# A residual convolution and mixture kernel: order of the first aggregations, zero products on TensorE, and ScalarE's load order

### Which function is being tuned?

```python
# first layer: grouped convolution (4 groups, 9 taps) plus a per-sample constant
ctx = cond @ c_weight.T                                  # 128 x 64
x = x + conv1d(x, weight, pad=4, groups=4) + ctx[:, :, None] + bias[None, :, None]
# second layer: a 64x64 matrix per sample, mixed from 8 experts
h = gelu(cond @ W0 + b0); h = gelu(h @ W1 + b1)
att = softmax(h @ W2 + b2)                               # 128 x 8
agg_w = einsum('bk,koi->boi', att, weight)               # 128 x 64 x 64
agg_b = att @ bias_k
x = x + einsum('boi,bih->boh', agg_w, x) + agg_b[:, :, None]
```

### Which lines change?

`still` is a 128x512 region of zeros in the output buffer, filled by GpSimd. TensorE multiplies zeros by zeros (`keep_on`, 256 columns per product, result in a PSUM bank that the convolution later starts afresh): 4 products ahead of the network, 3 ahead of the attention's transposition, 2 behind it and 7 behind the first aggregation. Of the four aggregations one now stands ahead of the first convolution group, and one ahead of each of the other three groups. The product with the constants moves behind the fourth group. ScalarE's queue loads the second half of the positions first, in every load, and its load of the third block is issued after the second eviction pair instead of after the fourth.

```diff
+        still = zout[:, 3, 0:BANK]
...
+            nc.gpsimd.memset(still, 0.0).then_inc(stilled, 1)
             nc.gpsimd.memset(warm[:], 0.0).then_inc(zeroed, 1)
...
# ScalarE, load(u, slot)
-                for i in range(2):
+                for i in (1, 0):
                     for t in range(2):
                         act.dma_start(*x_piece(slot, u, i, 1, t)).then_inc(x_in[slot], 16)
...
             for a in range(CH):
                 gather(a, 0)
                 gather(a, 1)
-            load(2, 0)
+                if a == 1:
+                    load(2, 0)
...
+            def keep_on(n):
+
+                for _ in range(n):
+                    nc.tensor.matmul(yps[:, 3 * BANK:3 * BANK + BANK // 2], still[:, 0:P], still[:, 0:BANK // 2],
+                                     start=True, stop=True)
+
+            pe.wait_ge(stilled, 1)
+            keep_on(4)
             pe.wait_ge(mlp_in, 16)
...
+            keep_on(3)
             pe.wait_ge(soft, 3)
             nc.tensor.matmul(sps[:, 0:NS], att[:].rearrange("p o e -> p (o e)"), eye,
                              start=True, stop=True).then_inc(mm, 1)
+            keep_on(2)
             pe.wait_ge(beta_made, 2)
             pe.wait_ge(soft, 4)
             pe.wait_ge(mix_eye, CH)
             aggregate(0)
-            aggregate(1)
-            aggregate(2)
+            keep_on(7)
             pe.wait_ge(w_sum, 1)
             conv(0, 0, 0)
+            aggregate(1)
+            conv(0, 0, 1)
+            aggregate(2)
+            conv(0, 0, 2)
             aggregate(3)
-            conv(0, 0, 1)
+            conv(0, 0, 3)
             pe.wait_ge(agg_out, 2 * CH)
             pe.wait_ge(const_eye, 1)
             nc.tensor.matmul(gps, beta[:], consts, start=True, stop=True).then_inc(const_mm, 1)
-            conv(0, 0, 2)
-            conv(0, 0, 3)
             conv(1, 1, 0)
```

More of the change, by code:

```diff
@@ L97, in build @@
         mlp_in, const_in, w_in, mix_in = (sem(n) for n in ("mlp_in", "const_in", "w_in", "mix_in"))
-        zeroed = sem("zeroed")
+        zeroed, stilled = sem("zeroed"), sem("stilled")
         margins = sem("margins")
```

### What does the profiler show before the change?

One profiled execution on the slowest core, in us unless ns is written; L12 is line 12 of the kernel. 1 busy time (PEld: TensorE's weight loads), 2 busy tenths in 40 slices (PEclk: granted clock), 3 DMA queues, 4 the chain that ended last, 5 costly groups with the idle time before them and its releaser, 6 DMA issues.

```text
span 258.6 us, 5721 instructions
## 1 busy us (share of the span) xinstructions
PE 241.1 (93%) x2144; PEld 112.5 (44%) x2144; DVE 225.9 (87%) x146; ACT 88.1 (34%) x142; POOL 25.1 (10%) x48
## 2 busy tenths in 40 slices
PE   2579989999999999999999999999999999999980
PEld 1322323344444444444444455555555555554520
DVE  1350599999999999999999999999999999999871
ACT  2352301233333334241414333333334142333091
POOL 0010152010101001010101010100101010101000
PEclk9999999999999999999999999999999999999998
DMA  7999619999999999999999999999999998544078
GB/s 229 313 253 207 146 38 223 272 214 313 278 260 344 227 381 249 369 252 331 298 314 285 294 325 290 330 250 370 261 361 246 329 301 294 215 162 165 0 309 340
DMA packets 29337, 68.77 MB, mean 266 GB/s; under 512 B 3264, under 2 KB 5312, under 8 KB 29328
## 3 DMA queue, kind: packets, MB, share of 16 engines
q1 hardware_dynamic: 19392, 51.31, 63.0%
q10 hardware_dynamic: 9936, 17.34, 28.5%
HBM read 35.08 MB, written 33.55 MB: 265 GB/s over the span
## 4 chain that ended last, share of the span: by engine, by line
PE 80%; issue 7%; DVE 6%; ACT 2%; DMA 2%; ACTq 0%; POOLq 0%; DVEq 0%; POOL 0%
PE yps L475 56%; PE zps L495 18%; PE zps L458 3%; DVE ycol L372 2%; DVE xph L364 2%; DMA mlps<-in_mlp 2%; DVE ynat L381 1%; ACT mixt L291 1%; PE zps L522 1%; PE yps L522 1%; ACT zout L283 1%; ACT L312 0%; PE zps L562 0%; POOLq L44 0%; ACTq L306 0%
## 5 line engine op out<-in xcount | busy, mean ns | idle before, releaser
L475 PE MATMUL yps<-xph,wraw 64*64 64x512 f32 x1488 | 169.9, 595 | 1.3 <-DVE xph L364 1.1
L283 ACT ACTIVATE zout<-zps,gamu 128x512 f32<-128x512 f32 x120 | 72.8, 688 | 136.6 <-PE zps L495 117.0
L475 PEld LDWEIGHTS yps<-xph,wraw 64*64 64x64 f32 x1488 | 76.7, 133 | 88.5 <-issue 88.4
L372 DVE STREAM_TRANSPOSE ycol<-yps 128x1024 f32<-128x1024 f32 x62 | 75.7, 1227 | 13.7 <-PE yps L475 12.6
L364 DVE STREAM_TRANSPOSE xph<-xin 128x2112 f32<-128x2112 f32 x32 | 74.7, 2337 | 0.0
L381 DVE STREAM_TRANSPOSE ynat<-ycol 128x2048 f32<-128x2048 f32 x30 | 67.6, 2290 | 1.1
L495 PE MATMUL zps<-ynat,mixv 64*64 64x512 f32 x480 | 61.4, 609 | 0.7 <-ACT zout L283 0.6
L495 PEld LDWEIGHTS zps<-ynat,mixv 64*64 64x64 f32 x480 | 24.6, 132 | 28.8 <-issue 28.7
L228 POOL COPY mixv<-mixt 128x512 f32 (+1 forms) x16 | 17.6, 1099 | 176.9 <-ACT zout L283 176.9
L291 ACT ACTIVATE mixt<-zps 128x1024 f32<-128x1024 f32 x8 | 7.8, 1021 | 11.7 <-PE zps L458 11.7
L458 PE MATMUL zps<-zout 32*128 32x512 f32 x32 | 9.2, 1011 | 2.2 <-ACT mixt L291 1.3
(11 more groups left out here) (47 smaller groups left out, 30.4 us busy)
## 6 DMA issues: line engine op xcount, KB each, us to landing
out<-zout SPq DMA_DIRECT2D x60, 512.0 KB, 9.6
xin<-in_x SPq DMA_DIRECT2D x60, 258.0 KB, 9.1
xin<-in_x ACTq DMA_DIRECT2D x60, 258.0 KB, 8.5
out<-xin SPq DMA_DIRECT2D x4, 512.0 KB, 4.3
xin<-in_x ACTq DMA_DIRECT2D x4, 132.0 KB, 5.8
xin<-in_x SPq DMA_DIRECT2D x4, 130.0 KB, 5.8
xin<-in_x SPq DMA_DIRECT2D x4, 128.0 KB, 6.2
xin<-in_x ACTq DMA_DIRECT2D x4, 126.0 KB, 6.2
```

Of the source, the lines that this page charges most:

```text
L283: nc.scalar.activation(zout[:, o].rearrange("p (i c j q) -> p c i j q", i=2, c=2, q=PH)[:, c], zps[:, at:at + BANK].rearrange("p (q i j) - ...
L372: nc.vector.transpose(ycol[:, :, :, :, :, g].rearrange("p i s j q c -> p i (s j) q c"), yps[:, 2 * BANK * (g % 2):2 * BANK * (g % 2) + 2 * ...
L475: last = nc.tensor.matmul(yps[C * c:C * c + C, at:at + BANK].rearrange("p (s f) -> p s f", s=S // 2), wsum[rows, b, g], xph[slot][c][rows, ...
```

### How fast was the old version?

| what | value |
|---|---|
| median of 3 runs | 261.31 us (260.1 to 261.76) |
| the profiled execution | 261.07 us, its span 258.6 us |
| TensorE matmul busy | 241.1 us (93%) |
| VectorE busy | 225.9 us (87%) |
| ScalarE busy | 88.1 us (34%) |
| GpSimd busy | 25.1 us (10%) |
| DMA | 68.77 MB, mean 266 GB/s |

### Did it help?

The kernel now needs 1.0% less time.

| what | before | after |
|---|---|---|
| median beside each other | 261.53 us | 258.66 us |
| ratio, with 95% interval | | 0.9897 (0.9856 to 0.9937) |
| the profiled execution, its span | 261.07 us, 258.6 us | 258.25 us, 256.5 us |
| TensorE matmul busy | 241.1 us | 244.7 us |
| VectorE busy | 225.9 us | 226.5 us |

The kernel became 1.0% faster, 2.9 us by the medians; the forecast was 5.7 us. Each of these medians is over four executions of which one was slow (326.33 us before, 261.93 us after); without it they are 261.31 and 258.25 us. Timed a second time, apart from this, the changed kernel took 258.38 us beside 260.88 us, with the ratio 0.992 (0.9893 to 0.9946). The gain is thus 2.5 to 3.1 us, depending on the timing.

What follows compares the result with a forecast made beforehand. The prediction took a serial chain (conditions, attention, aggregation, first convolution) to bound the start and VectorE the rest. VectorE's earlier resumption less the possible clock hold, 6.8 - 1.1 = 5.7 us, gave about 255.6 us, range 253.6 to 259.2.

Steps and rivals of the forecast that it cites:

- VectorE paces the kernel behind the start: After the start VectorE bounds the kernel, busy 177.9 of 180 us; time falls by as much as its steady work begins earlier.
- Three aggregations with their evictions held the first convolution: In VectorE's 9.78 us idle gap before, TensorE does two aggregations that each wait for an eviction, 14.98 to 21.2 us.
- The zero products make the first convolution short: At the start, the first convolution was to take 2.8 us, from 16.3 us, instead of 4.80 us at the low clock.
- VectorE resumes at 19.2 us: After the first convolution, VectorE was to resume near 19.2 us instead of 26.0, a gain of 6.8 us.
- the hold at the three: With the clock still low, three zero products last beyond 10.1 us and hold the attention chain by about 1.3 us.
- the end of the seven at 16 us: Behind the first aggregation, seven zero products at about 0.53 us each or less were to end near 16 us.
- Behind the start, VectorE's idle time is about that of before: Aggregations of 1.1 us and convolutions of 2.8 us alternate with VectorE's 1.25 and 2.33 us, leaving about the earlier idle time.
- The later constants idle TensorE by 1.6 us, but not VectorE: The constants' chain comes about 1 us later, idling TensorE about 1.6 us; VectorE has three transposes to do then.
- The loads' order is worth zero: The changed order of ScalarE's loads was put at zero effect on the time.
- 6.8 forecast: At the start, the gain in us from VectorE resuming near 19.2 instead of 26.0 us.

### Why was the prediction right in its direction and twice too large?

The main cause of the measured 2.9 us is the order: with one aggregation instead of three ahead of the first convolution, VectorE's steady work begins 4.7 us earlier. Of the 4.7 us 2.6 are lost again, 1.8 of them because TensorE then stands idle for the constants. With the order and the loads changed but no zero product, the kernel took 258.56 us, as much as the changed kernel's 258.66 and 258.38 us in two timings. With the small product that finishes the constants also moved one convolution group later it took 256.55 us without zero products and 256.69 us with them.

Below, "column work" is VectorE's transposing of a convolution group out of PSUM, and the "lead" is how much earlier than in the kernel before VectorE does the same work.

- **VectorE paces the kernel behind the start, so the time falls by what VectorE begins earlier and keeps.** Right. It is busy 177.9 of the 180 us from 60 to 240 before, and its lead of 2.42 us at the third step of 8 samples was still 2.15 us at the last. The spans of the two profiled executions differ by 2.1 us, their times by 2.8 us; the 0.7 us between lies outside the spans and stays unexplained.
- **Three aggregations with their evictions held the first convolution.** Right. Without zero products it started at 16.27 instead of 21.12 us, as soon as the transposes of x were done, and VectorE's first column work came at 21.06 instead of 26.00 us.
- **The zero products make the first convolution short, and VectorE resumes at 19.2 us, or 1.1 us later if the clock is low at the three zero products ahead of the attention's product.** This step missed by 2.1 us, of which the forecast had taken off 1.1 us. The convolution did shrink from 4.80 to 2.81 us, the length of the second group in both kernels. But the zero products cost as much as they gave. The three took 0.98 us each, and the attention's product came at 11.41 us, against 10.16 before. The two behind it, to which the prediction gave no time, took 0.96 us each, and the first aggregation began at 13.68 us, against 11.78 before. The seven behind that were about as short as forecast, 0.47 us each, but ended at 18.4 us and not at 16, 1.07 us after the transposes of x. VectorE resumed at 21.27 us, 0.2 us later than without any zero product. The prediction named the hold at the three as 1.3 us and took off 1.1 us for it, but left the end of the seven at 16 us; the hold moved those as well. With the three and the two left out the seven took 4.71 us and the convolution began at 18.45 us, so this changed nothing.
- **Why the three were slow.** The granted clock was 0.78 from 5 to 10 us and 0.54 from 10 to 15 us in the changed kernel; in windows of 0.25 us it reads 1.00 until 7.75, 0.50 from 8.0 to 14.5, and 1.00 again from 14.75 us on. The three ran at 0.50 throughout, and the seven, from 15.18 us on, at 1.00. The first four zero products took 3.47 us, 0.87 each, and the network's first product behind them 0.49 instead of 0.79 us, so by the durations TensorE became faster near their end. It was slow again at the three, after small products with gaps (0.97 us idle ahead of one at 7.7 us). In a second profile of the same kernel the granted clock was 0.87 from 10 to 15 us and VectorE resumed at 19.70 us, with a time of 256.71 us. There 0.50 ended between 11.25 and 11.5 us, against 14.5 to 14.75 us in the first, so the moment varies for one and the same program; no run here shows the reason.
- **Such good executions do not show in the median.** Over ten executions of the changed kernel the median was 258.38 us, against 258.56 us over ten of it without zero products. Their share of the gain is too small to measure here.
- **Behind the start, VectorE's idle time is about that of before.** Nearly. The second column work follows 2.56 us of waiting, as before (2.55). At the fourth, 0.30 us of waiting is new, since one aggregation (1.07 us from its start to that of the convolution behind it) stands ahead of the fourth convolution group.
- **The later constants idle TensorE by 1.6 us, but not VectorE.** This is the step that failed and that cost most: it put at nothing for VectorE what took 1.8 us of its lead. TensorE idled 1.77 us, about as foreseen. The product with the constants now stands behind the fourth convolution group and ran at 32.56 us, against 29.67 before, and GpSimd was done with the constants at 38.05 us, against 35.17, while TensorE came to the small product that needs them sooner. The prediction looked only at the next convolution, which VectorE did not need yet. TensorE however had five pieces of work in a row after the small product (a convolution group, two mixes, two more groups), and no slack over them: from 38.20 to 48.3 us it had no gap, and VectorE waited 0.29 us at the third and 1.33 us at the fourth column work of the second step. With the small product one convolution group later both waits were gone, and the loss of lead between the first column work and the end fell from 2.58 to 0.78 us; in the two profiles of the changed kernel it was 2.58 and 2.59 us, and without zero products 2.58 us. By the medians the move is worth 1.7 to 2.0 us with zero products (258.38 and 258.66 to 256.69) and 2.0 us without (258.56 to 256.55). These medians come from different timings on at least two chips. By the ratios to the kernel before, timed beside each, it is worth 1.1 to 1.7 us with zero products and 2.2 us without.
- **The loads' order is worth zero.** Right, as far as it was tried. Alone in the kernel before it gave the ratio 0.9995 (0.9971 to 1.0019), although the output's transfers then landed in 5.9 instead of 9.6 us.

The sum, then, for the profiled execution: 6.8 forecast less 2.1 at the start is the 4.73 us seen; less 0.45 up to the first column work of the second step, 1.86 from there to that of the third step, where TensorE's idleness for the constants acts, and 0.27 in the rest is the 2.15 us at the end. What zero products would do in the old order was not tried, so it stays open whether they are worthless there too.

### What carries over to other kernels?

When an early stage is moved forward, follow every later chain that did not move forward with it, here the constants through ScalarE and GpSimd, and move its consumer behind work that is ready. For an idle gap on an engine that is itself nearly full, sum its work up to the last result that the pacing engine needs, not only to the next one. Work that is only there to keep a clock up must end ahead of the real inputs, even at the low clock; price it at that length, here 0.98 us for a product that took 0.47 us behind the aggregation.

### What did the runs show of the hardware that was not expected?

- The first 24 matmuls of the convolution took 4.80 us before, and later ones 2.81 us, though the granted clock reads 1.00 from 0 to 25 us in that profile. If a lower clock made them slow, the column did not show it here, nor in the changed kernel from 0 to 5 us, where it also reads 1.00 while four zero products took 0.87 us each, against 0.47 later.
- TensorE was busy for 5.98 of the 6.14 us from 14.98 us before with aggregations of 32 rows, and the first convolution behind them was still slow (4.80 us). Without zero products the convolution began 4.85 us earlier, after 2.45 us of idleness, and was as slow (4.73 us); the group behind it took 2.81 us both times. So in these two traces the work became faster behind the convolution's start and not behind the aggregations.
- One and the same program, profiled twice, had its attention product at 11.41 and 10.87 us and its first column work at 21.27 and 19.70 us.
- The order in which one queue takes its halves brought the output's median landing from 9.6 to 5.9 us in one profile of each, with the same bytes and the same time of the kernel.
- The last four output transfers took 4.3 us to land at the median in five of the eight profiles, and 5.4, 5.6 and 6.1 us in the other three, each the longest execution of its kernel.
